# Three vector instructions of a graph layer read one of their two operands from PSUM

## What was changed

Three operands move from SBUF to PSUM. The differences stay in `ps_z`, where the subtraction now writes them in place, and relu times W2 reads them from there. The edge weights are written to a PSUM tile (`ps_wgt`) by a second sigmoid of ScalarE beside the one that writes the weights into a column of `scaled_x`. The column numbers for the one-hot comparison, which were bfloat16 in SBUF, are copied once as float32 to PSUM (`ps_col`). The waits follow: TensorE may write `ps_z` again after relu times W2, no longer after the subtraction.

```diff
+        ps_wgt = ps_log[:, 0:2 * BT].rearrange("p (b t) -> p b t", b=2)
+        ps_col = ps_hid[:, 0:P]
...
             dve.wait_ge(rel_ready, 3)
+            v.tensor_copy(ps_col, col_no[:, :]).then_inc(col_placed, 1)
+            dve.wait_ge(col_placed, 1)
...
             def own_side(g):
                 b, buf = g % 2, g % (2 * NB)
-                wait(pe, z_read, g - 1)
+                wait(pe, relu_ready, g - 1)
...
                 pe.wait_ge(scaled, g + 1)
+                pe.wait_ge(wgt_col_ready, g + 1)
...
                 act.wait_ge(logit_ready, g + 1)
+                nc.scalar.activation(ps_wgt[:, b, 0:n], logit[:, b, 0:n], ACT.Sigmoid,
+                                     bias=b2_col[:, :]).then_inc(wgt_ready, 1)
                 nc.scalar.activation(scaled_x[:, b, 0:n, F], logit[:, b, 0:n], ACT.Sigmoid,
-                                     bias=b2_col[:, :]).then_inc(wgt_ready, 1)
+                                     bias=b2_col[:, :]).then_inc(wgt_col_ready, 1)
...
             def difference(g):
                 b, n, lo = g % 2, tiles_of(g), (g % NB) * BT
-                wait(dve, logit_ready, g - 1)
                 dve.wait_ge(z_ready, g + 1)
                 dve.wait_ge(gathered[g % NB], 16 * (BT * chunk_of(g) + n))
-                v.tensor_tensor(diff[:, b, 0:n, :], ps_z[b][:, 0:n, :], gath[:, lo:lo + n, 0:F],
+                v.tensor_tensor(ps_z[b][:, 0:n, :], ps_z[b][:, 0:n, :], gath[:, lo:lo + n, 0:F],
                                 ALU.subtract).then_inc(z_read, 1)
 
             def weigh(g):
                 b, n = g % 2, tiles_of(g)
+                wait(dve, logit_ready, g - 1)
                 dve.wait_ge(z_read, g + 1)
-                v.scalar_tensor_tensor(diff[:, b, 0:n, :], diff[:, b, 0:n, :], 0.0,
+                v.scalar_tensor_tensor(diff[:, b, 0:n, :], ps_z[b][:, 0:n, :], 0.0,
...
             def add_logit(g):
-                wait(dve, wgt_ready, g - 1)
+                wait(dve, wgt_col_ready, g - 1)
...
                 v.tensor_tensor(hot_en[:, b, 0:n, :],
-                                col_bf[:, :].rearrange("p (a n) -> p a n", a=1).to_broadcast([P, n, P]),
+                                ps_col.rearrange("p (a n) -> p a n", a=1).to_broadcast([P, n, P]),
...
                 v.tensor_tensor(scaled_x[:, b, 0:n, 0:F], gath[:, lo:lo + n, F:2 * F],
-                                scaled_x[:, b, 0:n, F:F + 1].to_broadcast([P, n, F]), ALU.mult).then_inc(scaled, 1)
+                                ps_wgt[:, b, 0:n].rearrange("p (t a) -> p t a", a=1).to_broadcast([P, n, F]),
+                                ALU.mult).then_inc(scaled, 1)
...
-            v.tensor_copy(col_bf[:, :], col_no[:, :])
```

More of the change, by code:

```diff
@@ L114, in build @@
         col_no = sb("col_no", [P, P])
-        col_bf = sb("col_bf", [P, P], BF16)
         row_no = sb("row_no", [P, 1])
@@ L225, in build @@
         rel_ready = sem("rel_ready")
+        col_placed = sem("col_placed")
         rows_in = sems("rows_in", RING)
@@ L249, in build @@
         wgt_ready = sem("wgt_ready")
+        wgt_col_ready = sem("wgt_col_ready")
         hot_en_ready = sem("hot_en_ready")
```

## What the kernel has to compute

```python
theta = x[dst] - x[src]
w = sigmoid(relu(theta @ W1 + b1) @ W2 + b2)
agg = segment_sum(w * theta, dst, num_segments=n_nodes)
indeg = segment_sum(ones((edges, 1)), dst, num_segments=n_nodes)
out = layernorm(x + agg + indeg * (x @ W4 + b4))
```

## The kernel as it stood

| | before |
|---|---|
| median of 3 runs | 4841.87 us (4839.99 to 4842.82) |
| profiled execution: time, span | 4840.87 us, 4839.0 us |
| POOL (GpSimd) busy | 3546.2 us, 73% |
| DVE (VectorE) busy | 2946.9 us, 61% |
| PE busy, weight loads | 1946.4 us, 1768.2 us |
| ACT (ScalarE) busy | 1142.3 us, 24% |
| mean DMA rate | 144 GB/s |
| chain that ended last | POOL 64%, issue 20%, DMA 9%, DVE 4%, SPq 2% |

### Profiler output for the unedited kernel

The page is one execution under the profiler, slowest core; times in us unless marked ns, Lnnn a source line. Parts: engine busy times, 40 slices in busy tenths (PEclk is TensorE's granted clock), DMA queues, the critical chain, the costliest instruction groups (busy, mean ns, idle before and its releaser), DMA issues.

```text
span 4839.0 us, 40106 instructions
## 1 busy us (share of the span) xinstructions
PE 1946.4 (40%) x10601; PEld 1768.2 (37%) x10601; DVE 2946.9 (61%) x4642; ACT 1142.3 (24%) x1610; POOL 3546.2 (73%) x3230
## 2 busy tenths in 40 slices
PE   2324434433344444444444343344444344433443
PEld 2223333333334333343333333333333333333333
DVE  2246766666666666666666666666666666666666
ACT  2222222222222222222222222222222222222221
POOL 0047777777777777777777777777777777777776
PEclk7556665666655666666666666666666666666666
DMA  3345455554544444454555554555544555455443
GB/s 108 112 160 147 143 145 146 155 151 146 145 145 144 144 145 146 146 146 146 147 150 150 146 145 146 146 145 144 146 146 145 145 146 149 147 151 150 145 145 99
DMA packets 291716, 695.94 MB, mean 144 GB/s; under 512 B 122877, under 2 KB 166011, under 8 KB 276997
## 3 DMA queue, kind: packets, MB, share of 16 engines
q0 software_dynamic: 154704, 422.65, 31.2%
q1 hardware_dynamic: 136783, 270.69, 17.3%
HBM read 663.08 MB, written 30.00 MB: 143 GB/s over the span
## 4 chain that ended last, share of the span: by engine, by line
POOL 64%; issue 20%; DMA 9%; DVE 4%; SPq 2%; ACT 0%; PE 0%; POOLq 0%; DVEq 0%; ACTq 0%
POOL arena L618 64%; DMA arena<-table,src_at 6%; DMA parts_of<-raw_src 3%; SPq L434 1%; DVE diff L760 1%; DVE diff L754 1%; DVE logit L768 1%; DVE scaled_x L781 1%; SPq L429 1%; DVE hot_en L773 0%; DMA arena<-in_dst 0%; SPq L327 0%; PE ps_sum L647 0%; DMA firsts<-in_dst 0%; POOLq L616 0%
## 5 line engine op out<-in xcount | busy, mean ns | idle before, releaser
L618 POOL DMA_INDIRECT arena<-table,src_at x3223 | 3545.5, 1100 | 1266.2 <-issue 1255.8
L647 PE MATMUL ps_sum<-scaled_x,hot_en 128*128 128x130 f32 x6446 | 1431.6, 408 | 1373.8 <-DVE scaled_x L781 1373.8
L647 PEld LDWEIGHTS ps_sum<-scaled_x,hot_en 128*128 128x128 f32 x6446 | 1320.5, 310 | 1469.9 <-issue 1469.0
L754 DVE TENSOR_TENSOR diff<-ps_z,arena 128x896 f32<-128x896 f32 x461 | 501.2, 1087 | 1534.5 <-DMA arena<-table,src_at 1487.8
L705 ACT ACTIVATE scaled_x<-logit,b_col 128x7 f32<-128x7 f32 x461 | 141.3, 307 | 2883.9 <-DVE logit L768 2839.0
L768 DVE TENSOR_REDUCE logit<-diff 128x7 f32<-128x896 f32 x461 | 498.8, 1082 | 37.2 <-DVE diff L760 2.3
L773 DVE TENSOR_TENSOR hot_en<-col_bf,rel 128x896 f32<-128x896 bf16 x461 | 515.2, 1118 | 0.0
L760 DVE SCALAR_TENSOR_TENSOR diff<-diff,w_rows 128x896 f32<-128x896 f32 x461 | 503.2, 1092 | 15.7
L781 DVE TENSOR_TENSOR scaled_x<-arena,scaled_x 128x896 f32<-128x896 f32 x461 | 497.7, 1080 | 2.3 <-ACT scaled_x L705 2.3
L631 PE MATMUL ps_z<-parts,hot_ne 126*128 126x128 bf16 x3223 | 358.8, 272 | 340.8 <-ACT hot_ne L698 330.7
L698 ACT ACTIVATE hot_ne<-away,ones_col 126x896 bf16<-126x896 bf16 x461 | 479.8, 1041 | 43.6 <-ACT away L690 1.5
(11 more groups left out here) (94 smaller groups left out, 683.0 us busy)
## 6 DMA issues: line engine op xcount, KB each, us to landing
arena<-in_dst SPq DMA_DIRECT2D x115, 1764.0 KB
arena<-table,src_at POOLq DMA_INDIRECT x3223, 3.5
parts<-parts_of SPq DMA_DIRECT2D x461, 31.5 KB
table<-arena SPq DMA_DIRECT2D x25, 500.0 KB
parts_of<-raw_src SPq DMA_DIRECT2D x25, 375.0 KB
window<-in_x SPq DMA_DIRECT2D x116, 64.0 KB
out<-yout SPq DMA_DIRECT2D x116, 64.0 KB
arena<-in_x SPq DMA_DIRECT2D x25, 250.0 KB
```

What stands on the lines that cost most here:

```text
L618: nc.gpsimd.indirect_dma_start(gath[:, (g % NB) * BT + t, :], None, table, bass.IndirectOffsetOnAxis(ap=src_at[:, g * BT + t:g * BT + t + ...
L647: last = nc.tensor.matmul(ps_sum[:, 0:SW], hot_en[:, b, t, :], scaled_x[:, b, t, :], start=(g == 0 and t == 0), stop=(stop and t == tiles_ ...
L754: v.tensor_tensor(diff[:, b, 0:n, :], ps_z[b][:, 0:n, :], gath[:, lo:lo + n, 0:F], ALU.subtract).then_inc(z_read, 1)
```

## Expected

GpSimd's back-to-back gathers bound the kernel: 286 + 4,016 + 27 us made 4,329 us of span, 4,331 us of time, plus 35 us gave 4,366 us. Up to some 150 us might come back; the strongest opposite case was about 4,900 us.

## Measured

The kernel now needs 10.3% less time.

The changed kernel takes 4345.82 us (median; 4333.41 to 4348.83) against 4842.34 us before on the same chip (medians of four runs each): a ratio of 0.8967, 95% interval 0.8946 to 0.8987, or 10.3% faster.

A forecast was written before the change was run, and what follows sets the result against it.

The forecast's parts named there:

- What bounds the kernel: Main stage, 285.9 to 4812.1 us: GpSimd issues 3,223 gathers back to back, so the end moves with one gather's issue time.
- waits for the ring: GpSimd's gathers: a few waits when gathers land late, counted with small vector instructions in 35 us added.
- The hold as the source of the surplus: Gathers' mean 1,100 ns over median 946 ns, 496 us in all: GpSimd held off while VectorE reads two SBUF tensors.
- The doubt about the sum to the logits: Sum over `diff` on VectorE, still reading SBUF: if it holds GpSimd off too, up to some 150 us come back.
- No cost on VectorE: PSUM operands cost VectorE nothing that matters: the subtraction already takes 1,087 ns with one; VectorE idles 1,534.5 us.
- The way to about 4,900 us: Strongest opposite case: the three PSUM-form instructions still hold GpSimd off and each takes 0.1 us longer; no chance given.
- The second sigmoid: Extra ScalarE instruction writing the weights to PSUM: claimed to lie off GpSimd's chain; no size given.
- the later release of `ps_z`: TensorE's permission to rewrite `ps_z` comes later: claimed to lie off GpSimd's chain; no size given.
- its floor: Whole run: 286 us, plus 3,223 x (0.946 + 0.30) = 4,016 us, plus 27 us: 4,329 us span, 4,331 us time.
- its margin: 35 us added for small vector instructions keeping two SBUF operands once per chunk and a few ring waits: 4,366 us.

## Looking back

### Why the prediction was right

The main cause: GpSimd starts 3,223 gathers one behind the other and sets the end, and a gather was held off when it started while VectorE ran an instruction that reads two tensors from SBUF. Three large instructions per batch did that; the change left each with one SBUF operand. Gathers that met these three were late by 492.9 us in all before and by nothing after, the mean gather fell from 1,100 to 948 ns, and the 489.8 us that this saves are nearly all of the 495.9 us by which the span shrank.

**What bounds the kernel (GpSimd's back-to-back gathers): right.** Its waits are all but "issue" in both kernels, and after the change a gather starts every 1.2528 us, where it was 1.4048 us. The waits for the ring did not grow (11.3 us after, 10.4 us before).

**The hold as the source of the surplus: right, and shown for each instruction alone.** Putting one operand back in SBUF at a time gave 4558.72 us for the weights, 4512.93 us for the column numbers and 4477.04 us for the differences, where the kernel before took 4854.07 us on that chip. Each time gathers were late (over 20 ns beyond their usual 946 ns) inside the one instruction whose operand was put back and inside none of the four other large ones. The prediction had read the hold from one late gather inside relu times W2, and took it over to the comparison and the product without a row for them; the runs bear that out. It is the number of tensors read from SBUF that counts. Not their bytes: two bfloat16 inputs held gathers off as well. Not the writes: relu times W2 with both inputs in SBUF took 4477.04 us with its result in SBUF and 4481.8 us with it in PSUM. Not the PSUM operand as such: the sum to the logits reads one tensor from SBUF and nothing from PSUM, and after the change none of the 296 gathers that started in it was late. And not the changed waits: all of them stayed when the column numbers went back to SBUF, and the time came back even so.

The Trainium skill, page "SBUF — State Buffer", section "Who interferes with whom", says that a VectorE instruction with two SBUF inputs contends with a GpSimd instruction that reads SBUF, and that one with at most one SBUF input outside certain performance modes does not. The runs agree: 203.7, 158.6 and 130.9 us of lateness with two inputs, no late gather with one. The gathers read their row numbers from SBUF (`src_at`); that this read is what waits is not shown by a run.

**The doubt about the sum to the logits, which still reads SBUF (up to 150 us): it costs nothing.** 296 gathers after the change started while it ran, and none was late. The trace of before already had 7 such gathers, none of them late; the prediction had not looked there.

**No cost on VectorE: right.** The three instructions before:

```profile
L773 DVE TENSOR_TENSOR hot_en<-col_bf,rel 128x896 f32<-128x896 bf16 x461 | 515.2, 1118 | 0.0
L760 DVE SCALAR_TENSOR_TENSOR diff<-diff,w_rows 128x896 f32<-128x896 f32 x461 | 503.2, 1092 | 15.7
L781 DVE TENSOR_TENSOR scaled_x<-arena,scaled_x 128x896 f32<-128x896 f32 x461 | 497.7, 1080 | 2.3 <-ACT scaled_x L705 2.3
```

Relu times W2, the comparison and the product take 1,091, 1,079 and 1,078 ns with a PSUM operand, where they took 1,092, 1,118 and 1,080 ns; the subtraction that writes PSUM takes 1,097 instead of 1,087 ns. The way to about 4,900 us, by which these forms hold GpSimd off just as before and take 0.1 us longer, did not come about: of the 996 gathers that started inside the three, none was late. The second sigmoid takes 123.1 us of ScalarE, whose busy time rose by 80.6 us, off GpSimd's chain as forecast. With the later release of `ps_z` the subtraction waited 53.3 us for TensorE, where it was 46.0 us.

**The sum: its floor was right, its margin was not.** First gather, 3,223 floors of 1.246 us and the 27 us behind the last one made 4,331 us. The 35 us added for small instructions and waits for the ring were the mis-sized term: the small instructions that still read two tensors from SBUF made gathers late by 2.1 us, two large ones at the start by 5.8 us, and the waits for the ring (37, of at most 0.3 us) were no longer than the usual gap between gathers. From the first gather's start to the last one's took 4,036.4 us where the floor had 4,016 for them; about 8 of these 20 us are that lateness, most of the rest the gap ahead of a gather, which is 0.305 us and not 0.30. The first gather came 6.2 us earlier. So 4,366 us was 20 us above the measured 4345.82 us, 4% of the gain.

### What to carry to other kernels

Where GpSimd starts a kernel's gathers, compare the mean of that group with its median: a mean well above it, at a fixed idle time in front, is time in which something holds GpSimd off, and the timeline tells which VectorE instruction was running. Count the tensors that VectorE reads from SBUF in each long instruction; moving one of two to PSUM cost VectorE nothing here, and each of the three instructions of 461 x 1.08 us, put back alone, cost the gathers 129 to 207 us. The busy shares don't show it, since a held gather counts as busy.

### What the runs showed of the hardware

- Which of the two waits turns on some 0.03 us, and it can be VectorE. In the kernel before, 307 of 460 one-hot comparisons, both inputs in SBUF, had a gather that started at most 0.027 us after them: these gathers took 942 to 956 ns, as usual, and it was the comparison that took longer, 1,126 to 1,151 ns, where none of the others took over 1,083 ns. The 37 gathers that started 0.028 to 0.059 us after a comparison all waited for its end, and took 1,835 ns or more. The timeline of before has both:

```profile
2022.65 1.08 DVE L773 TENSOR_TENSOR hot_en<-col_bf,rel 128x896 f32<-128x896 bf16 x1
2022.71 1.84 POOL L618 DMA_INDIRECT arena<-table,src_at  x1 [0.30 <-issue]
...
2043.06 1.14 DVE L773 TENSOR_TENSOR hot_en<-col_bf,rel 128x896 f32<-128x896 bf16 x1
2043.07 0.94 POOL L618 DMA_INDIRECT arena<-table,src_at  x1 [0.30 <-issue]
```

- With one input in PSUM neither waits: with the differences alone back in SBUF, 322 comparisons had a gather at that same place; none took over 1,082 ns, and no gather was late. This is why the comparison's mean fell by 39 ns with the change: the 307 long ones had cost 17.5 us, and its busy time fell by 17.6 us.
- The two sides are far from equal. The instruction loses at most 0.07 us, to a gather that starts beside it; one that is further on costs it nothing: with the weights alone back in SBUF, 246 of 460 products began between 0.13 us after a gather's start and its end, and took 1,083 ns on average, the others 1,084. A held gather waits for the instruction's end and needs 0.82 us more, which made it up to 0.93 us late in an instruction of 1.08 us.
- So the lateness depends on where gathers and instructions meet, and shifts with the kernel: the product made gathers late by 223.6 us among the three and by 203.7 us alone, the comparison by 124.9 and 158.6 us, relu times W2 by 144.4 and 130.9 us.
- Short instructions hold off next to nothing: three of 0.35 us per chunk cost 2.1 us in the whole run.
